# DMA transposes, row norms on ScalarE into PSUM, int16 quantising and an accumulating store in a graph-attention kernel

## What was changed

All transposes of the steps are made by DMA from SyncE's queue: the high and the low half of x (12 blocks of 128x128 each), the halves of p and of f (8 blocks each), and xq as before (12). ScalarE normalises the rows of x from SBUF into three PSUM banks and copies the high half from there; VectorE takes the low half. p is split into halves before it is transposed. ScalarE writes the second norm as int16, and one VectorE instruction clips it into xq, in place of a clip and a rounding. Every group of the output but the last two is first filled with the bias by a DMA, VectorE adds x1 and the scaled z, and GpSimd issues a DMA that adds the result to the output; x gets its bias in place, in four buffers instead of two. Some small terms move from VectorE to GpSimd. The units of y of step 0 go to eight banks in another order, TensorE makes the scores ahead of the output o, and q's units follow one another; the drain after the last step has an order of its own.

```diff
-        q_bank = [ps[:, i, :] for i in (2, 1, 3)]
-
-        pt_bank = [ps[:, i, :] for i in (3, 0)]
-        ft_bank = [ps[:, i, :].bitcast(F16) for i in (0, 2)]
-        gt_bank = [ps[:, i, :] for i in (2, 1)]
-        xt_bank = [ps[:, i, :] for i in (0, 1, 2)]
+        q_bank = [ps[:, i, :] for i in (0, 1, 2)]
+
+        gt_bank = ps[:, 0, :]
+        xn = ps[:, 0:C, :].rearrange("p c n -> p (c n)").rearrange("p (g d) -> p g d", g=G)
+        FIRST = (0, 2, 4, 6, 1, 3, 5, 7)
         s_bank = ps[:, 3, :]
         max_bank = ps[:, 7, 0:3 * P].rearrange("p (n m) -> p n m", n=3)
         mx = s_bank[:, 0:2 * G].rearrange("p (k g) -> p k g", k=2)
...
 
-        x_t = sb("x_t", [P, 2, G, D])
+        x_t = sb("x_t", [P, 4, G, D])
...
         nm1 = sb("nm1", [P, G])
-        xn = sb("xn", [P, G, D])
-        xb = sb("xb", [P, 2, G, D])
+        xh = sb("xh", [P, C, G, P], F16)
+        xl = sb("xl", [P, C, G, P], F16)
...
         nm2 = sb("nm2", [P, G])
-        xq = sb("xq", [P, G, D], BF16)
-        xqt = sb("xqt", [P, G, C, P], BF16)
+        flat_y = y32[:].rearrange("p c d -> p (c d)").bitcast(BF16)
+        xq = flat_y[:, 0:G * D].rearrange("p (g d) -> p g d", g=G)
+        xqt = flat_y[:, G * D:2 * G * D].rearrange("p (g c m) -> p g c m", g=G, c=C)
 
 
         flat_w = w_in[:].rearrange("p n c d -> p (n c d)")
         o_t = flat_w[:, 0:2 * G * D].rearrange("p (s g d) -> p s g d", s=2, g=G)
-        v2 = flat_w[:, 2 * G * D:3 * G * D].rearrange("p (g d) -> p g d", g=G)
+        v2 = flat_w[:, 2 * G * D:2 * G * D + G * D // 2].bitcast(mybir.dt.int16).rearrange("p (g d) -> p g d", g=G)
 
 
...
+        def y_bank(t, n):
+
+            return ps[:, FIRST.index(n), :] if is_first(t) else ring_w[n % 4]
+
...
+            def fill_out(t, quarter):
+
+                g = t.value
+                dst = out_dram[g] if isinstance(g, int) else \
+                    out_dram[bass.ds(g, 1)].rearrange("k n g d -> (k n) g d")
+                if t.peeled and t.value == 0:
+                    sp.wait_ge(b_loaded, 16 * 3)
+                sp.dma_start(dst, brow[:, 2, :].rearrange("p (o d) -> p o d", o=1).to_broadcast([P, G, D])
+                             ).then_inc(filled[quarter], 16)
 
...
+            def normalised_t(t, half, made, src, dst, into):
+
+                sp.wait_ge(ident_ready, 1)
+                sp.wait_ge(made, t + 2)
+                sp.wait_ge(s_ps, t + 0)
+                sp.dma_start_transpose(dst[:, 1 - half].rearrange("p c (g m) -> p (c g) m", g=G),
+                                       src[:].rearrange("p c g m -> p (c g m)")).then_inc(into, 16)
 
             def quantised_t(t, count, graphs):
 
...
+            def p_t(t):
+
+                sp.wait_ge(ident_ready, 1)
+                sp.wait_ge(p_lo_done, t + 0)
+                sp.wait_ge(gt_ps, t - 1)
+                sp.dma_start_transpose(pt_hl[:].rearrange("p h g m -> p (h g) m"),
+                                       p_hl[:].rearrange("p h g m -> p (h g m)")).then_inc(pt_in, 16)
+
+            def f_t(t):
+
+                sp.wait_ge(ident_ready, 1)
+                sp.wait_ge(f_lo_done, t + 0)
+                sp.wait_ge(o_ps[G - 1], t - 1)
+                sp.dma_start_transpose(ft_hl[:].rearrange("p h g m -> p (h g) m"),
+                                       f_hl[:].rearrange("p h g m -> p (h g m)")).then_inc(ft_in, 16)
+
+            def step(t, quarter, b, c):
+                half = quarter % 2
+                if within(t, 1):
+                    normalised_t(t, half, xh_done, xh, xt_hi, xt_hi_in)
+                    normalised_t(t, half, xl_done, xl, xt_lo, xt_lo_in)
                 if c:
                     quantised_t(t, t - 1, (0, G))
-                    g = t.value - 2
-                    for i in range(G):
-                        sp.wait_ge(out_done[i], t - 1)
-                    dst = out_dram[g] if isinstance(g, int) else \
-                        out_dram[bass.ds(g, 1)].rearrange("k n g d -> (k n) g d")
-                    sp.dma_start(dst, o_t[:, half]).then_inc(stored[half], 16)
-                if not (t.peeled and t.value + 2 >= NG):
-
-
-                    sp.wait_ge(xb_done, t + 1)
+                if b:
+                    p_t(t)
+                    f_t(t)
+                if within(t, 2):
+
                     sp.wait_ge(keep_done, t + 1)
                     sp.wait_ge(masked_done, t + 1)
-                    load(t, half, 2)
-
...
-            def transposes_x(t, b):
-
-                pe.wait_ge(xn_done, t + 2)
-                pe.wait_ge(ft_done, t + 0)
-                transpose_x(0)
-                pe.wait_ge(q_lo_done[1], t + 1)
-                transpose_x(1)
-                if b:
-                    pe.wait_ge(gt_lo_done, t + 0)
-                else:
-                    pe.wait_ge(q_lo_done[0], t + 1)
-                transpose_x(2)
-
-
-
-            def p_t(t, late=0):
-
-                pe.wait_ge(pn_done, t + 0)
-                for i in range(G):
-                    mm = pe.transpose(pt_bank[late][:, P * i:P * (i + 1)], pn[:, i, :], ident[:])
-                mm.then_inc(pt_ps, 1)
-
-            def f_t(t, late=0):
+            def pf_t(t):
 
                 pe.wait_ge(f_lo_done, t + 0)
-                for h in range(2):
-                    for i in range(G):
-                        mm = pe.transpose(ft_bank[late][:, P * (G * h + i):P * (G * h + i + 1)],
-                                          f_hl[:, h, i, :], ident16[:])
-                mm.then_inc(ft_ps, 1)
-
-            def pf_t(t, late=0):
-
-                pe.wait_ge(pt_lo_done, t + 0)
+                pe.wait_ge(pt_in, landed(t, 0))
                 for i in range(G):
                     rows = slice(P * i, P * (i + 1))
-                    mm = product(gt_bank[late][:, rows], [
...
+            def first_ys(t, half):
+
+                pe.wait_ge(xt_hi_in, landed(t, 1))
+                pe.wait_ge(xt_lo_in, landed(t, 1))
+                for p, n in enumerate(FIRST):
+                    if p == 2:
+                        a_maxima()
+                    if p == 4:
+                        pe.wait_ge(v_ready, 1)
+                    if p == 5:
+                        pe.wait_ge(prep_sb, 2 + 4 * C)
+                    y_unit(t, half, n)
+                value_biases()
+                pe.wait_ge(a_ready, 1)
+                pe.wait_ge(y_lo_done[FIRST[0]], 1)
...
-            def step(t, half, b, c):
-                ys_and_q0(t, half, b, c)
+            def step(t, quarter, b, c):
+                half = quarter % 2
+                if is_first(t):
+                    first_ys(t, half)
+                else:
+                    ys(t, half, b, c)
+                if within(t, 1) and not is_first(t):
+                    pe.wait_ge(xl_done, t + 2)
+                for j in range(C):
+                    if is_first(t):
+                        pe.wait_ge(y_lo_done[FIRST[j]], 1)
+                    q_unit(half, j)
+                if is_first(t):
+                    pe.wait_ge(prep_sb, 3 + 4 * C)
                 if c:
                     if t.peeled and t.value == 2:
                         pe.wait_ge(wq_ready, 1)
                     z_units(t, range(G))
                 if b:
-                    pe.wait_ge(scores_read, t + 0)
-                    p_t(t)
-                    f_t(t)
-                q_unit(half, 1)
-                if b:
                     pe.wait_ge(q_lo_done[0], t + 1)
                     pf_t(t)
-                pe.wait_ge(pt_lo_done, t + 0)
-                q_unit(half, 2)
-                transposes_x(t, b)
+                    pe.wait_ge(scores_read, t + 0)
+                scores(t, half)
                 if b:
                     o_units(t, half, c)
-                scores(t, half)
 
             def finish():
 
 
...
+                t1, t2 = last(pe)
+                pf_t(t1)
+                pe.wait_ge(ft_in, landed(t1, 0))
                 pe.wait_ge(gt_lo_done, t1 + 0)
                 for n in range(G):
-                    product(ring_w[n][:, 0:D], o_pairs(0, n)[1], opens=False).then_inc(o_ps[n], 1)
+                    pe.wait_ge(x1_done[n], t1 - 1)
+                    o_unit(0, n)
                 pe.wait_ge(xqt_loaded, landed(t1, -1))
                 for n in range(G):
-                    pe.wait_ge(x1_done[n], t1 + 0)
-                    z_unit(n)
+                    z_unit(n, ps[:, n, :])
                 for h in range(2):
                     pe.wait_ge(xqt_loaded, landed(t2, -1 + h))
                     for n in (2 * h, 2 * h + 1):
-                        pe.wait_ge(out_done[n], t2 - 2)
-                        z_unit(n)
+                        pe.wait_ge(x1_done[n], t1 + 0)
+                        z_unit(n, ring_w[n])
 
...
+            def x_norm(t, ahead):
+
+                act.wait_ge(nm1_done, t + (ahead + 1))
+                act.wait_ge(xl_done, t + ahead)
+                if ahead == 2:
+                    act.wait_ge(gt_lo_done, t + 0)
```

(293 more changed lines are left out.)

468 lines of the change are left out of this document (216 added, 252 removed).

## What the kernel has to compute

```python
def reference(x, adj, L0_gnn_W1, ..., L0_ffn_weight_t, L0_ffn_bias):
    # _L0_gnn_ref(x, section_mask_full, sentence_mask_full, W1, b1, ...), both masks are adj
    ...
        sec = section_mask_full.astype(x.dtype)
        sen = sentence_mask_full.astype(x.dtype)
        mask0 = section_mask_full == 0
        mask1 = section_mask_full == 1
        q = x @ W1.T + b1
        k = x @ W2.T + b2
        att = jnp.einsum('bnd,bmd->bnm', q, k) / 28.0
        dia_att = jax.nn.softmax(jnp.where(mask0, NEG, att), axis=2)
        prior_att = jax.nn.softmax(jnp.where(mask0, NEG, 2.0 * sec + 4.0 * sen), axis=2)
        fusion_att = jax.nn.softmax(jnp.where(mask0, NEG, dia_att * prior_att), axis=2)
        g_x1 = jnp.einsum('bnm,bmd->bnd', fusion_att, x) @ W3.T + b3
        no_self_att = jax.nn.softmax(jnp.where(mask1, NEG, att), axis=2)
        g_x2 = jnp.einsum('bnm,bmd->bnd', no_self_att, g_x1) @ W4.T + b4
        return g_x1 + g_x2
    ...
        x_int8 = jnp.clip(jnp.round(x_flat / ACT_SCALE), -128, 127).astype(jnp.int8)
        acc_i32 = jnp.matmul(x_int8, weight_t, preferred_element_type=jnp.int32)
        out = acc_i32.astype(jnp.float32) * jnp.float32(EFF_SCALE) + bias
    ...
    x = x + _L0_gnn_ref(_layernorm(x, axis=-1), adj, adj, ...)
    x = x + _L0_ffn_ref(_layernorm(x, axis=-1), L0_ffn_weight_t, L0_ffn_bias)
    return x
```

## The kernel as it stood

| What | Value |
|---|---|
| Time, median of 3 | 516.99 us (516.92 to 518.06) |
| The profiled execution's own time, its span | 519.07 us, 516.6 us |
| TensorE busy | 488.2 us, 95% |
| VectorE busy | 462.1 us, 89% |
| ScalarE busy | 333.1 us, 64% |
| GpSimd busy | 305.9 us, 59% |
| Share of the chain that ended last: VectorE, ScalarE, TensorE, GpSimd, issue | 33, 25, 15, 9, 7% |
| Clip, all four graphs (VectorE, L1147), mean | 1.08 us |
| Quantise, all four graphs (VectorE, L1153), mean | 1.22 us |
| Evictions of p's high half and of transposed f (ScalarE, L840, L845), mean | 0.58 us, 1.02 us |
| Low half of transposed x (VectorE, L1093), mean of 3 a step | 0.68 us |
| DMA transpose of xq, 12 blocks of 128x128, from issue to landing | 3.7 us median |
| Start of the group of TensorE that follows the transposes of x at 216.16 | 217.92 us |

### Profiler output for the unedited kernel

How to read it: one execution, slowest core, us unless ns; L and a number is a source line. 1 busy time by engine, 2 the same in 40 slices (tenths; PEclk the granted TensorE clock), 3 DMA queues, 4 the chain that set the end, 5 groups by cost and what they waited for, 6 DMA issues and landing times.

```text
span 516.6 us, 10322 instructions
## 1 busy us (share of the span) xinstructions
PE 488.2 (95%) x3382; PEld 302.7 (59%) x3382; DVE 462.1 (89%) x1154; ACT 333.1 (64%) x855; POOL 305.9 (59%) x426
## 2 busy tenths in 40 slices
PE   6998999999999999999999999999999999998673
PEld 4555556565656566565656565665656565665341
DVE  2777889999999999999999999999999999987865
ACT  3535876758585877757584868767584858766531
POOL 0305276756666776756666666767666667764534
PEclk9999999999999999999999999999999999999876
DMA  8400203221414123122314132132214141110035
GB/s 266 137 2 1 82 2 99 76 83 37 139 30 143 34 78 96 61 81 67 106 30 142 30 114 58 61 92 80 81 30 142 30 142 31 63 32 1 0 92 153
DMA packets 53054, 39.09 MB, mean 76 GB/s; under 512 B 26522, under 2 KB 53027, under 8 KB 53027
## 3 DMA queue, kind: packets, MB, share of 16 engines
q1 hardware_dynamic: 53008, 38.75, 26.2%
q10 hardware_dynamic: 18, 0.00, 0.0%
HBM read 19.88 MB, written 12.58 MB: 63 GB/s over the span
## 4 chain that ended last, share of the span: by engine, by line
DVE 33%; ACT 25%; PE 15%; POOL 9%; issue 7%; DMA 1%; POOLq 0%; DVEq 0%; SPq 0%; ACTq 0%
PE ps L490 11%; ACT ex L780 9%; ACT w_in L827 6%; DVE x L1075 5%; DVE w_in L1069 5%; DVE st L1080 5%; ACT y_hi L775 5%; PE ps L496 4%; DVE q_lo L1086 4%; DVE f L1177 3%; ACT fexp L814 3%; POOL fn L1425 3%; POOL rs L1370 3%; ACT f_hl L836 2%; DVE f_hl L1186 2%
## 5 line engine op out<-in xcount | busy, mean ns | idle before, releaser
L490 PE MATMUL ps<-yw_hi,xt_hi 128*128 128x384 f16 (+1 forms) x384 | 125.2, 326 | 1.2 <-DVE xt_lo L1093 1.2
L490 PE MATMUL ps<-yw_hi,xt_lo 128*128 128x384 f16 (+1 forms) x384 | 124.9, 325 | 0.0
L490 PE MATMUL ps<-yw_lo,xt_hi 128*128 128x384 f16 (+1 forms) x384 | 124.9, 325 | 0.0
L775 ACT ACTIVATE y_hi<-ps 128x384 f16<-128x384 f32 (+1 forms) x128 | 57.2, 482 | 76.7 <-PE ps L490 76.6
L780 ACT ACTIVATE ex<-masked,ebias,k_att 128x128 f32<-128x128 f32 x192 | 92.1, 486 | 2.4 <-DVE ebias L1126 2.4
L1367 POOL TENSOR_SCALAR ve<-mv 128x4 f32<-128x4 f32 (+1 forms) x33 | 14.2, 430 | 118.6 <-DVE mv L1204 71.5
L1402 POOL TENSOR_TENSOR w_in<-x,brow 128x384 f32<-128x384 f32 x64 | 73.1, 1174 | 0.1
L1063 DVE TENSOR_TENSOR y_lo<-ps,y_hi 128x384 f16<-128x384 f32 (+1 forms) x128 | 68.5, 546 | 2.1 <-ACT y_hi L775 1.8
L1434 POOL TENSOR_TENSOR xb<-x_t,b 128x384 f32<-128x384 f32 x64 | 62.7, 1011 | 0.0
L490 PE MATMUL ps<-xt_lo,a_hi 128*128 128x512 f16 x144 | 54.6, 379 | 0.0
L490 PE MATMUL ps<-xt_hi,a_lo 128*128 128x512 f16 x144 | 54.6, 379 | 0.0
(11 more groups left out here) (140 smaller groups left out, 1159.2 us busy)
## 6 DMA issues: line engine op xcount, KB each, us to landing
x_t<-x SPq DMA_DIRECT2D x16, 768.0 KB, 4.6
out<-w_in SPq DMA_DIRECT2D x15, 768.0 KB, 3.6
adj_t<-adj SPq DMA_DIRECT2D x16, 256.0 KB, 4.8
w_in<-L_gnn_W SPq DMA_DIRECT2D x6, 192.0 KB, 3.7
w_in<-L_gnn_W SPq DMA_DIRECT2D x2, 576.0 KB, 9.5
out<-w_in SPq DMA_DIRECT2D x4, 192.0 KB, 2.9
brow<-L_gnn_b SPq DMA_DIRECT2D x2, 192.0 KB, 6.7
xqt<-xq SPq DMA_TRANSPOSE x17, 3.7
```

Of the source, the lines that this page charges most:

```text
L490: mm = pe.matmul(acc, st, mv, start=(opens and n == 0), stop=(closes and n == len(pairs) - 1))
L775: nc.scalar.activation(y_hi[:, half, i, lo:hi], ring_w[n % 4][:, 0:hi - lo], ACT.Copy).then_inc(y_hi_done[n], 1)
```

## Forecast, written ahead of the run

TensorE bounds the kernel: 1.5 to 2 us less in about 15 steps gives 22 to 30 us, step 0 may give 2 to 4, the drain may lose as much; 517 less 29 is 488 us, range 472 to 505.

## Measured

The kernel now needs 6.5% less time.

The changed kernel takes 483.98 us (median; 482.57 to 485.14), the kernel before 517.48 us in the same runs: a ratio of 0.935, 95% interval 0.933 to 0.938. The profiled execution took 483.75 us, with a span of 482.1 us.

A forecast was written before the change was run, and what follows sets the result against it.

The forecast's parts named there:

- latency in order: In each step, p and f return by a DMA of about 3.7 us, so p reaches TensorE about a microsecond late.
- its layout: The step laid out: p reaches TensorE about a microsecond after it wants it; 26.8 to 27.3 us a step.
- The start: Step 0, its units of y in eight banks: may give 2 to 4 us.
- The drain: What is left once the last step's work runs out: may lose as much as step 0 gives, to transpose latencies.
- The DMA rival: In each step, queued DMA work lands f 3 us late: 29 to 30 us a step, about 530 us; chance of slower 0.07.

## Review

### Why the prediction was right, and where a step of it missed

**The main cause.** In the kernel before TensorE was busy almost without a gap (59.84 of 60 us) and a step of four graphs took 28.74 us, of which 2.65 us were PE transposes of x, p and f. The change makes these by DMA; the step became 26.10 us, which is what TensorE's other work takes. Thirteen full steps carry 34.35 of the 34.5 us by which the profiled spans differ. With 16 transposes and 8 small products a step, about 2.2 us, put back on TensorE and all else as changed, the step grew by 2.19 us to 28.29 and the kernel took 517.48 us. That is the direct evidence that TensorE's work is what the time was paid for. The prediction's reading that TensorE bounds the kernel was right, and its sum for TensorE's work, 2.65 us less and about 26.1 left, was right to the tenth.

**The second condition, VectorE.** The prediction counted VectorE down from 27.6 to 24.6 us a step, below TensorE's 26.1. Over six whole steps it measured 24.9. This relief gains nothing by itself: the kernel before with the int16 quantise alone kept its step of 28.74 us and gained 2 us, in the drain. But without it the transposes gain only half in a step: with float32 quantising and three more row statistics on VectorE, which then was busy for 27.0 us a step, and no transposes on TensorE the step was 27.45 us and the time 509.55 us, about 8 us below the kernel before, as the start and the drain lost besides. With the int16 quantise alone undone in the changed kernel VectorE was busy for 26.0 us a step, the step was 26.52 us and the time 493.41 us. So the two engines' sums do not simply hide each other: with both at about 26 us the step was 0.4 us longer than either.

**The step that missed: latency in order.** The prediction had p come back to TensorE about a microsecond too late, and so forecast 26.8 to 27.3 us a step. The step was 26.10, and the steps gained 34 us where 22 to 30 were forecast. The queue and TensorE in the changed kernel, by start and duration:

```profile
249.40 1.26 SPq L436 DMA_TRANSPOSE pt_hl<-p_hl  x1
...
252.78 1.23 SPq L444 DMA_TRANSPOSE ft_hl<-f_hl  x1
```

```profile
255.52 0.83 PE L562 MATMUL ps<-pt_hl,f_hl 128*128 128x128 f16 x12
...
258.20 0.33 PE L562 MATMUL ps<-y_hi,ft_hl 128*128 128x384 f16 x1
```

Both transposes land 3.1 us after their issue (median), so p is there at 252.5, 3.0 us before TensorE wants it, and f at 255.9, 2.3 us before. With a spare transpose ahead of each, which delayed both by 1.3 us, the step stayed 26.10 us and the time was 484.72 us. So the forecast had p wrong by about 4 us. The prediction gives only the end of its layout, so which entries were too long stays open. Two that the rows bear on are the landing, 3.1 us and not the 3.7 of the twelve-block transpose, and ScalarE's exponentials. The chain of the kernel before shows four of them in 1.91 us, each an activation and a read of its accumulator that overlap, while the sum of their durations (0.48 and 0.19 us each) would be 2.7 us:

```profile
143.44 1.91 ACT ex L780 x8
```

**The start.** Step 0 in eight banks was to give 2 to 4 us, and y of step 2 came only 0.75 us earlier. By the two timelines y of step 0 began 0.80 us earlier (26.48 against 27.28), step 0 took 26.09 us against 24.89, and step 1 took 26.62 against 27.77. So step 0 gave nothing and lost 1.2 us, which is about what a spell at TensorE's lower clock cost in it (last section).

**The drain.** The drain was to lose 2 to 4 us to the latency of the transposes; step 15 with the drain lost 0.6 (62.8 to 63.4 us). That is two larger terms that nearly cancel, and the prediction had only one of them. With the int16 quantise undone in the changed kernel the same stretch took 66.5 us, 3.7 more than before the change, so the transposes by DMA and the new order together lost about what was forecast. The int16 quantise gave back 3.1 us there, and 3.6 when put alone into the kernel before; the prediction put this term at nothing. The chain of waits goes through the transpose of f by DMA, 3.05 us, where TensorE's own eight had been 1.01 us; the two of xq (3.58 and 2.74 us) were made by DMA before too (2.70 and 2.74 us). The row of the kernel before for f:

```profile
490.76 1.01 PE ps L564 x8
```

**The DMA rival.** The other side of the prediction had the five transposes, the fill, the loads and the accumulating store queue up until f lands 3 us late and the step becomes 29 to 30 us. The DMA work was estimated at about 20 us a step and measured 20.4, but f landed 2.3 us early. The DMA engines never set the pace: in the window from 150 to 210 us their share fell from 0.81 to 0.59 with the fill and the accumulation taken away, and the time was 484.75 us; it rose to 0.96 with 16 blocks more to transpose in each step, and the time was 484.72. The prefilled bias bought nothing either: with GpSimd adding it again, busy for 43.41 of 60 us where it had been 34.13, TensorE stayed busy for all of the 60.

**The total.** Forecast 488, measured 484. The step was forecast 0.7 to 1.2 us too long and counted 15 times where 13 steps carry the difference; the start was forecast 1 to 3 us too well. The 29 us taken off also do not follow from the terms as written: with a start that gives 2 to 4 us and a drain that may lose as much, 22 to 30 us are left, with 26 in the middle, so 491. That the total came as near as 4 us is in part luck, as these errors offset each other.

### What to carry to other kernels

Where one engine is busy without gaps, price a change by the starts of that engine's groups: what leaves it was gained in full here, since the next engine's sum was brought down in the same change (VectorE, 27.6 to 24.9 us). With that sum at 26.0 us, level with TensorE's 26.1, the step was 26.52, so leave some room below. A DMA of 3.1 us in place of 0.44 us of TensorE costs nothing in a pipelined step that wants the result 2 to 3 us after it lands, but in the drain, where nothing else is left to do, it stands on the chain. Before writing a layout by hand, take the pace of a run of instructions from their starts and not from the sum of their mean durations.

### What the hardware showed beyond what was expected

**A quantise that waits for GpSimd.** The int16 pass was expected to take half of 1.22 us and took 1.14 in most steps. The timeline of the changed kernel, GpSimd and VectorE, in two steps:

```profile
245.93 1.04 POOL L1483 TENSOR_TENSOR fn<-f,rf 128x512 f32<-128x512 f32 x1 [2.33 <-DVE rf L1224]
...
246.25 1.14 DVE L1195 TENSOR_SCALAR y<-w_in 128x1536 bf16<-128x1536 int16 x1
...
428.23 1.04 POOL L1483 TENSOR_TENSOR fn<-f,rf 128x512 f32<-128x512 f32 x1 [2.00 <-DVE rf L1224]
...
428.86 0.83 DVE L1195 TENSOR_SCALAR y<-w_in 128x1536 bf16<-128x1536 int16 x1 [0.71 <-ACT w_in L862]
```

and of the kernel before with the int16 quantise alone, where the pass meets other work of GpSimd:

```profile
226.03 3.87 POOL L1388 TENSOR_TENSOR w_in<-x,brow 128x384 f32<-128x384 f32 x4
...
229.50 0.82 DVE L1146 TENSOR_SCALAR xq<-w_in 128x1536 bf16<-128x1536 int16 x1
```

The pass starts 0.32 us after fn's start in the first pair and 0.63 us in the second, and ends 0.42 us after fn's end both times (246.97 to 247.39, 429.27 to 429.69). In the other kernel it starts 0.40 us before the end of GpSimd's bias addition and again ends 0.42 us after it (229.90 to 230.32). So its end follows the end of GpSimd's instruction, whichever that is, and not its own start; the pass itself seems to need about 0.4 us, and the rest is waiting. The Trainium skill, page "SBUF — State Buffer", section "Who interferes with whom", says that a tensor_scalar in a 2-port mode and a GpSimd operation exclude each other for a whole instruction, with whichever issues first going first. The traces agree with that here by the ends, 0.42 us after GpSimd's each time; in which mode the pass ran they do not show.

**A short idle time and the clock.** In step 0 TensorE waited 2.92 us for q_lo, and soon after it started again the granted clock fell to its lower level, 1.2 GHz: products of 128 columns that had started every 0.055 us started every 0.107 us from 50.01 to about 52.5.

```profile
49.29 0.22 PE L562 MATMUL ps<-xt_hi,q_hi 128*128 128x128 f16 x1 [2.92 <-DVE q_lo L1138]
49.34 0.22 PE L562 MATMUL ps<-xt_lo,q_hi 128*128 128x128 f16 x1
...
50.01 0.31 PE L562 MATMUL ps<-xt_hi,q_hi 128*128 128x128 f16 x1
50.12 0.31 PE L562 MATMUL ps<-xt_lo,q_hi 128*128 128x128 f16 x1
```

The window from 48 to 60 us has a mean granted clock of 0.86; in the kernel before, where the longest wait there was 1.39 us, it stayed at 1.00:

```profile
48.00:60.00 12.00, 10.12 (x75) 7.16 (x76) 6.13 (x13) 10.24 (x27) 10.56 (x16) 0.86 0.60 185
```

The 25 products between 49.90 and 52.57 took twice their time, 1.3 us more than at 2.4 GHz, which is more than the 0.75 us that the start gained in all. The wait does not bring this every time. In the changed kernel with the store as before TensorE waited the same 2.92 us, the clock stayed at 1.00 from 48 to 60 us, and step 0 took 24.82 us where it took 26.09 here. That confirms the price of 1.3 us and leaves open what decides whether the clock falls.
